# A two-layer graph network on one core: who stores the running sums, when the message sums are copied, and when two boundary tables are read

**Profiler page.** How to read it: one execution, slowest core, us unless ns; L and a number is a source line. 1 busy time by engine, 2 the same in 40 slices (tenths; PEclk the granted TensorE clock), 3 DMA queues, 4 the chain that set the end, 5 groups by cost and what they waited for, 6 DMA issues and landing times.

```text
span 2041.1 us, 39180 instructions
## 1 busy us (share of the span) xinstructions
PE 1545.3 (76%) x7464; PEld 1125.2 (55%) x7464; DVE 1705.2 (84%) x3488; ACT 1326.3 (65%) x3142; POOL 1178.1 (58%) x1196
## 2 busy tenths in 40 slices
PE   4587777777777569648888888888888888888711
PEld 2355454544545365226666666666666666667511
DVE  7888888788879579549999999999999999999752
ACT  1355444454445554139888898998889898989720
POOL 6666666656654000046777777777777777777431
PEclk7799999899899789769999999999999999999955
DMA  6633333333333433422222232222223222222155
GB/s 199 188 77 78 78 78 77 77 69 78 78 77 82 128 101 95 127 72 82 57 60 77 57 82 57 74 65 61 79 58 82 58 77 63 62 78 59 32 160 157
DMA packets 287692, 173.26 MB, mean 85 GB/s; under 512 B 103634, under 2 KB 269424, under 8 KB 287500
## 3 DMA queue, kind: packets, MB, share of 16 engines
q1 hardware_dynamic: 233892, 150.79, 26.0%
q0 software_dynamic: 38240, 9.70, 4.5%
q10 hardware_dynamic: 15466, 11.86, 1.8%
HBM read 104.79 MB, written 68.28 MB: 85 GB/s over the span
## 4 chain that ended last, share of the span: by engine, by line
PE 39%; issue 15%; ACT 15%; SPq 12%; DVE 11%; DMA 7%; POOL 1%; ACTq 1%; DVEq 0%; POOLq 0%
PE psum L1012 10%; PE psum L990 8%; ACT arena L1224 6%; ACT arena L1232 5%; SPq L504 5%; PE psum L970 4%; PE psum L958 4%; PE psum L981 4%; SPq L505 4%; DMA out_dram<-arena 2%; DMA msg_tab<-arena 2%; PE psum L821 2%; DVE arena L1500 1%; PE psum L841 1%; DVE arena L1548 1%
## 5 line engine op out<-in xcount | busy, mean ns | idle before, releaser
L766 POOL DMA_INDIRECT arena<-x_tab,arena x392 | 372.9, 951 | 349.1 <-DMA arena<-in_src_cols_dram 220.2
L735 POOL DMA_INDIRECT arena<-in_x_dram,arena x392 | 403.3, 1029 | 240.2 <-issue 126.0
L776 POOL DMA_INDIRECT ft_tab<-arena x392 | 384.3, 980 | 143.1 <-issue 116.7
L1881 DVE TENSOR_TENSOR arena<-psum,arena 128x512 f32<-128x512 f32 x392 | 268.8, 686 | 63.6 <-PE psum L958 51.8
L1012 PE MATMUL psum<-arena 128*128 128x256 f32 x784 | 217.4, 400 | 121.3 <-ACT arena L1232 121.2
L821 PE MATMUL psum<-w_sb,arena 128*128 128x256 f32 x784 | 217.5, 412 | 70.6 <-DVE arena L1500 67.1
L1906 DVE TENSOR_TENSOR_SCAN arena<-arena,psum 128x256 f32<-128x256 f32 x392 | 246.2, 670 | 0.8 <-PE psum L981 0.8
L1012 PEld LDWEIGHTS psum<-arena 128*128 128x128 f32 x784 | 133.4, 189 | 204.8 <-issue 162.8
L1001 PE MATMUL psum<-arena 128*128 128x256 f32 x784 | 223.1, 387 | 2.3 <-ACT arena L1219 2.3
L990 PE MATMUL psum<-arena 128*128 128x256 f32 x784 | 201.8, 380 | 0.1
L821 PEld LDWEIGHTS psum<-w_sb,arena 128*128 128x128 f32 x784 | 143.9, 199 | 101.9 <-DVE arena L1500 77.4
(11 more groups left out here) (219 smaller groups left out, 3385.6 us busy)
## 6 DMA issues: line engine op xcount, KB each, us to landing
agg_tab<-arena SPq DMA_DIRECT2D x392, 68.0 KB
arena<-flag_tab SPq DMA_DIRECT2D x49, 512.0 KB
arena<-dst_tab SPq DMA_DIRECT2D x49, 512.0 KB
row_tab<-arena SPq DMA_DIRECT2D x784, 4.0 KB
agg_tab<-arena SPq DMA_DIRECT2D x4, 1666.0 KB, 13.1
arena<-agg_tab SPq DMA_DIRECT2D x8, 816.0 KB, 4.9
arena<-in_x_dram SPq DMA_DIRECT2D x50, 128.0 KB, 4.2
arena<-in_x_dram,arena POOLq DMA_INDIRECT x392, 4.4
```

The source lines that it names most:

```text
L735: pool.indirect_dma_start(out=xin[q][:, b, t, :], out_offset=None, in_=x, in_offset=bass.IndirectOffsetOnAxis(ap=src0[q][:, b * CT + t:b * ...
L766: pool.indirect_dma_start(out=rows1[b][:, t, :], out_offset=None, in_=x1_tab, in_offset=bass.IndirectOffsetOnAxis(ap=src1[b][:, t:t + 1], ...
L776: pool.indirect_dma_start(out=ft_tab, out_offset=bass.IndirectOffsetOnAxis(ap=sc1[b][:, t:t + 1], axis=0), in_=fts[b][:, t, :], in_offset= ...
L1881: V.tensor_tensor(En[k % 8][:, t, :, :].rearrange("p m (o i) -> p m o i", i=C), bank[t][0:P, :].rearrange("p (m o i) -> p m o i", m=2, i=C ...
```

**Starting point.**

| | before |
|---|---|
| time, median of 3 runs | 2042.4 us (2038.2 to 2046.61) |
| profiled execution, its own time | 2043.32 us |
| profiled execution, span | 2041.1 us |
| PE, PEld busy | 1545.3 us (76%), 1125.2 us (55%) |
| DVE, ACT, POOL busy | 1705.2 us (84%), 1326.3 us (65%), 1178.1 us (58%) |

**Reference program.**

```python
h = relu(layernorm(x))
# layer 0
hid = silu(edge_attr_8 @ W1 + b1)                       # E x 64
We  = (hid @ W2 + b2).reshape(-1, 16, 16)
msg = einsum('ei,eio->eo', h[src], We)
aggr = segment_sum(msg, dst) / max(count(dst), 1)
x = x + silu(layernorm(aggr + h @ root + bias) * ln_w + ln_b + h)
# layer 1
h  = relu(layernorm(x))
e1 = (edge_attr_16 @ W_msg  + b_msg ).reshape(E, 16, 16) * h[src][:, :, None]
e2 = (edge_attr_16 @ W_attn + b_attn).reshape(E, 16, 16) * h[src][:, :, None]
attn = segment_softmax(e2, dst)                         # per node and channel pair
x = x + segment_sum(e1 * attn, dst).sum(axis=1)
```

**Modification.** In layer 0 a chunk's eight stores of running sums are split: SyncE issues those of the first six tiles (parts 0 and 1), ScalarE those of the last two (part 2), after its copies of the chunk and ahead of its casts and squares. In layer 1 ScalarE's list of a slot begins with the copy of the message sums (`asum`) of the step six back, which stood third. Two of the four boundary tables are read, all but their last group of 112 rows, in slot 188 of 196 of the loop, into memory of their own; after the loop come their last groups and the other two tables. VectorE adds block 0 to x after its work on the first half of the columns and block 1 after the second, rather than both after the second; ScalarE still waits for both halves. GpSimd's gather of boundary messages also waits for ScalarE's last copy of layer 0's inputs.

```diff
+EARLY = 2
+ASIDE = 8 * (STEPS // 8 - 1) + 4
...
-        top1, place[0] = place[0] - 2 * CT * C, base1
-        rows4 = [carve(EP, EG * W).rearrange("p (g w) -> p g w", g=EG) for _ in range(4)]
+        top1 = place[0] - 2 * CT * C
+        rows4 = [carve(EP, EG * W).rearrange("p (g w) -> p g w", g=EG) for _ in range(EARLY)]
+        place[0] = base1
+        rows4 += [carve(EP, EG * W).rearrange("p (g w) -> p g w", g=EG) for _ in range(4 - EARLY)]
...
+        def put(eng, i, q, b, part):
+
+            c = 4 * i + 2 * q + b
+            eng.wait_ge(l0_acc, 8 * c + min(3 * part + 3, CT))
+            for t in range(3 * part, min(3 * part + 3, CT)):
+                row = eng.value_load(row_t[0:1, bass.ds(c * CT + t, 1)], min_val=0, max_val=NJ + T - 1)
+                eng.dma_start(agg_tab[bass.ds(row, 1), :, :].rearrange("a p m -> (a p) m"), acc[b][:, t, :]
+                             ).then_inc(l0_put[b], 16)
...
                 if not first:
-                    for part in range(3):
-                        put(*before(i, q, b), part)
+                    for part in range(2):
+                        put(sp, *before(i, q, b), part)
                 keep_msg(i, q, b)
...
             def slot(i, k):
 
+                if isinstance(i, int) and 8 * i + k == ASIDE:
+                    for q in range(2):
+                        sp.wait_ge(l1_rowd[q], 16 * (ASIDE - 2))
+                    for m in range(min(EARLY, 2)):
+                        sp.dma_start(rows4[m][:, 0:EG - 1, :], ends_of(m, 0, EG - 1)).then_inc(b_early, 16)
...
             for m in range(4):
-                sp.dma_start(rows4[m], row_tab[m, :, :, :].rearrange("t q w -> (t q) w")
-                             .rearrange("(g p) w -> p g w", p=EP)).then_inc(b_in, 16)
+                first = EG - 1 if m < EARLY else 0
+                sp.dma_start(rows4[m][:, first:, :], ends_of(m, first, EG)).then_inc(b_in, 16)
...
             pool.wait_ge(s_zeroed_row, 16)
+            pool.wait_ge(l0_hb, NCH)
...
                 nc.scalar.activation(hb[:, bass.ds(c * NS * C, NS * C)],
                                      hx[q][:, b, CT:, :].rearrange("p t c -> p (t c)"), ACT.Copy).then_inc(l0_hb, 1)
+                if not first:
+                    if isinstance(c, int) and c == 1:
+                        act.wait_ge(s_row, 1)
+                        act.wait_ge(s_zeroed, 64)
+                    put(act, *before(i, q, b), 2)
                 if b == 1:
                     cast(i, q, 1)
...
             def slot(i, k):
+                if valid(i, k - 6):
+                    n, q = 8 * i + k - 6, (k - 6) % 2
+                    act.wait_ge(l1_F, n + 1)
+                    wait_pos(act, l1_rowa[q], 8 * (n - (k - 6) % 2))
+                    wait_pos(act, l1_Fc, n - 1)
+                    nc.scalar.activation(asum[q], bank[6][0:P, :], ACT.Copy).then_inc(l1_ac, 1)
                 if valid(i, k - 2):
...
                     nc.scalar.activation(both(bank[5][0:P, :]), lnd[q], ACT.Exp, scale=-1.0).then_inc(l1_R, 1)
-                if valid(i, k - 6):
-                    n, q = 8 * i + k - 6, (k - 6) % 2
-                    act.wait_ge(l1_F, n + 1)
-                    wait_pos(act, l1_rowa[q], 8 * (n - (k - 6) % 2))
-                    wait_pos(act, l1_Fc, n - 1)
-                    nc.scalar.activation(asum[q], bank[6][0:P, :], ACT.Copy).then_inc(l1_ac, 1)
...
-            act.wait_ge(b_d, 1)
+            act.wait_ge(b_d, 2)
...
-                ins = V.tensor_tensor(bm_w[:, h, :], bm_m[:, h, :], bm_x[:, h, :], ALU.subtract)
-            ins.then_inc(b_d, 1)
-            add_x1(0)
-            add_x1(1)
+                V.tensor_tensor(bm_w[:, h, :], bm_m[:, h, :], bm_x[:, h, :], ALU.subtract).then_inc(b_d, 1)
+                add_x1(h)
```

More of the change, by code:

```diff
@@ L256, in gnn_kernel @@
         assert place[0] <= base1 + 10 * ENDS
-        assert 4 * EG * W <= 10 * ENDS
+        assert (4 - EARLY) * EG * W <= 10 * ENDS
         psum = ctx.enter_context(nc.psum_tensor("psum", [128, 8 * 512], F32))
@@ L380, in gnn_kernel @@
         b_in = sem("b_in")
+        b_early = sem("b_early")
         b_row = sem("b_row")
@@ L463, in chunks_of, with before @@
             return 1 if isinstance(i, int) and 2 * i + q == PAIRS - 1 else 2
+        def put(eng, i, q, b, part):
[5 more added lines that the diff above has]
+                             ).then_inc(l0_put[b], 16)
+        def before(i, q, b):
+            return (i, q, b - 1) if b else (i, 0, 1) if q else (i - 1, 1, 1)
         @block.sync
@@ L497, in load_split @@
                              ).then_inc(sp_in, 16)
[L499 to L506, removed]
             def keep_msg(i, q, b):
@@ L513, in keep_msg @@
                              ).then_inc(l0_kept[b], 16)
-            def before(i, q, b):
-                return (i, q, b - 1) if b else (i, 0, 1) if q else (i - 1, 1, 1)
             def after(i, q, b, n):
@@ L587, in _ @@
             for part in range(3):
-                put((NCH - 1) // 4, (NCH - 1) // 2 % 2, (NCH - 1) % 2, part)
+                put(sp, (NCH - 1) // 4, (NCH - 1) // 2 % 2, (NCH - 1) % 2, part)
             sp.wait_ge(l0_put[0], 128 * (NCH // 2 + 1))
@@ L654, in rows_of, with ends_of @@
                 return row_tab[m, bass.ds(16 * i + 2 * k, 2), :, :].rearrange("t q w -> q t w")
+            def ends_of(m, lo_, hi_):
+                return row_tab[m, :, :, :].rearrange("t q w -> (t q) w").rearrange("(g p) w -> p g w", p=EP)[:, lo_:hi_, :]
             def slot(i, k):
+                if isinstance(i, int) and 8 * i + k == ASIDE:
[3 more added lines that the diff above has]
+                        sp.dma_start(rows4[m][:, 0:EG - 1, :], ends_of(m, 0, EG - 1)).then_inc(b_early, 16)
+                    if EARLY > 2:
+                        for q in range(2):
+                            sp.wait_ge(l1_rowl[q], 8 * (ASIDE - 4))
+                        sp.dma_start(rows4[2][:, 0:EG - 1, :], ends_of(2, 0, EG - 1)).then_inc(b_early, 16)
                 if valid(i, k - 6):
@@ L1273, in _ @@
             run_slots(act, slot)
+            act.wait_ge(b_early, 16 * EARLY)
             act.wait_ge(b_in, 64)
@@ L1948, in _ @@
             run_slots(dve, slot, ch, LINKS1)
-            dve.wait_ge(b_in, 64)
-            V.tensor_tensor(rows4[0], rows4[0], rows4[1], ALU.subtract).then_inc(b_row, 1)
             V.tensor_scalar(bm_nf, live_e[:, :], 2.0, -1.0, ALU.mult, ALU.add)
@@ L1956, in _ @@
             link(V.tensor_scalar(bm_sf, bm_sf, BIG, None, ALU.mult))
+            dve.wait_ge(b_early, 16 * EARLY)
+            V.tensor_tensor(rows4[0][:, 0:EG - 1, :], rows4[0][:, 0:EG - 1, :], rows4[1][:, 0:EG - 1, :], ALU.subtract)
+            dve.wait_ge(b_in, 64)
+            V.tensor_tensor(rows4[0][:, EG - 1:, :], rows4[0][:, EG - 1:, :], rows4[1][:, EG - 1:, :], ALU.subtract
+                            ).then_inc(b_row, 1)
             dve.wait_ge(b_Tc, 12)
```

**Outcome.** The edit saved 3.2% of the run time.

| | before | after |
|---|---|---|
| time, median of 4 runs | 2040.3 us (2037.99 to 2046.61) | 1975.41 us (1973.4 to 1976.79) |
| ratio, 95% interval | | 0.9676 [0.9651, 0.9702] |
| profiled execution, span | 2041.1 us | 1973.1 us |
| DVE, ACT, POOL busy in the span | 84%, 65%, 58% | 86%, 68%, 60% |

What follows compares the result with a forecast made beforehand. It took SyncE's issue to bound layer 0, TensorE's wait for copied sums, with GpSimd close behind, layer 1, and table reads the end. Savings of 45 + 28 + 10 = 83 us gave 1959 us, 8 chances in 10 between 1915 and 2005.

Steps and rivals of the forecast that it cites:

- Layer 0 bound by SyncE's issue: Layer 0: eight stores of running sums hold SyncE 8.71 us; moving two to ScalarE was to save 45 us in all.
- the balance per pair of chunks: Layer 0: 2.4 us of SyncE's time freed per chunk, VectorE losing about 2.5 us per pair, leaving some 1.8 us per pair.
- The way to a slower kernel: Layer 0 grows 30 us from ScalarE's late stores, layer 1 gives only 10 us: 2055 us; slower had chance 0.06.
- Layer 1's wait of 121 us for the copied sums: Layer 1: TensorE's last product of a step waits 0.62 us in 196 steps; copied first, that goes, counted as 28 us.
- GpSimd as the one limit: Layer 1: GpSimd's scatters and gathers take 992 us of a loop of about 1036 us, leaving 28 us rather than 121.
- 10 us after the loop: After the loop: half the tables read early saves about 5 us, adding to x after the first half 5 us more.

**Why the prediction was right in sum and wrong in two terms.**

The prediction added up 83 us less: 45 from layer 0, 28 from layer 1, 10 from the end of the kernel. The kernel became 66 us faster by the ratio (3.24% of 2040.3), and the main cause is layer 1: with only the copy of the message sums moved to the head of ScalarE's list, so that TensorE's last product of a step no longer waits for it, the kernel took 2001.6 us against 2042.2, 40.5 us less. With only layer 0's stores moved it took 2022.7 us, 19.5 us less. So layer 0 was taken for more than twice what it gave and layer 1 for some 12 us too little, and that these two errors partly cancelled is luck. The rest, about 6 us by difference and 10.8 us in the traces, falls to the end of the kernel, which had no run of its own; single runs lie up to 6.3 us from the median of their kernel, and differences of a few us are not told apart by them.

- **Layer 0 bound by SyncE's issue, 45 us to be had: the bound was right, the size was not.** SyncE's six stores take 6.3 us instead of 8.7 for eight, and its backlog is gone. Layer 0 became 22.7 us shorter, with 3.4 us lost again behind it. The failed step is the balance per pair of chunks. The prediction set 4.8 us of SyncE's time against 2.5 us of new waiting for ScalarE and kept 1.8 (the difference is 2.3; for the other 0.5 it gave no reason). VectorE, which paces layer 0 once SyncE does not, had only 81.3 us in 22 pairs, 3.7 us each, of waits for message stores and for TensorE to give back, and its wait for ScalarE's squares rose from 8.6 to 70.5 us, 2.8 us each. What is left, 0.9 us per pair, agrees with the measured 26.3 to 25.5 us. The time saved on an engine is worth no more than the waits that it ends elsewhere.
- **What the two stores cost on ScalarE.** With the squares put ahead of the two stores the kernel took 1941.2 us, 34 us less than as changed, and the wait fell to 37.6 us. So the stores cost 32.9 us of waiting, 1.5 us per pair where the prediction took 2.5. The other 29 us of the new wait, 1.3 us per pair, are a term that the prediction did not have: with its other waits gone VectorE comes to the squares before ScalarE has them, even with the two stores behind them. What holds ScalarE up then was not tried; the stores of the pair's other chunk still come earlier in its list. The way to a slower kernel that the prediction named, 3 us per pair more of this wait than the 2.5 taken, did not come, as the whole wait grew by 2.8; its terms, 30 us more and 10 less, give 2062 us from 2042, or 2052 with the 10 us of the end, and not its 2055.
- **Moving issues to another engine.** The Trainium skill says in "DMA: Bandwidth & Descriptors", section "Issuing engines are not separate DMA queues", that starting DMAs from several engines only saves the time that a sequencer takes to start them, which is usually small beside the transfer. The trace agrees that this time is what moved. In layer 0 it mattered: 1.2 us per store with its register load set the pace, and ScalarE pays for two of them now, standing 31.6 us in all before the 23 instructions that form the squares, where it did not stand in the kernel before.
- **Layer 1's wait of 121 us for the copied sums would go, but GpSimd would leave only 28 us: right in mechanism, too small by 10.** TensorE's wait at the last product of a step went from 121.3 to 2.2 us, and the loop became 37.9 us shorter, although TensorE now waits 99.2 us at another product for ScalarE's copy of the transposed maxima. GpSimd went nearly full: in 1000 to 1800 us, 608.1 us of work and 188.8 us between issues, 796.9 of 800; before, it had 20.6 us of other waits there. The step that failed is the size of the bound: the prediction set 992 us of work and issue time, as fixed, against a loop of 1036 us, and took 28 of the 44 us between them without a reason. No row gives 1036 us: from its first product to its last the loop took 1054.3 us. Nor was the issue time fixed: between these two products it fell from 241.4 to 231.1 us, besides GpSimd's other waits, which fell from 67.7 to 40.6 us.
- **GpSimd as the one limit: incomplete.** VectorE reached its limit at the same place, busy 773.7 of 800 us. One GpSimd scatter less per chunk took 1974.1 us, half of VectorE's last reduction 1973.4 us, both together 1958.4 us, against 1975.4. Either engine holds layer 1 where it is. With both cuts neither is full, and what limits the loop then stays open.
- **Occupancy as a sign of the limit.** The Trainium skill says in "Perfetto Trace Analysis", section "Identifying the Most-Contended Engine", that for Vector, Scalar and GPSIMD the occupancy tells the bottleneck. For VectorE, the fullest of the three at 97%, this agrees with the runs. But GpSimd is busy 76% (608.1 of 800 us), ScalarE 93%, and the runs show GpSimd, not ScalarE, beside VectorE at the limit: the 0.3 us between its instructions have to be counted as its own time. The measurement decides.
- **10 us after the loop: right in size.** The traces show 10.8 us: the subtraction of two tables comes 5.0 us sooner after the loop, the first addition to x another 7.1 us sooner after that (5.3 us of it is the work on the second half of the columns, which the addition no longer stands behind), and nearly all of it reaches the end, since the output blocks follow one another from there. This was read from the traces alone.

**What to carry to other kernels.**

When work is moved from a saturated queue to an engine that works in order, look for what stands behind it in that engine's list and who waits for it: here two stores that stood ahead of the squares cost 34 us. Price the relief by the waits that it ends on the next engine, not by the time that it frees. And where cutting one engine's work gives nothing, cut the next fullest with it before calling either innocent.

**What the runs showed of the hardware.**

In layer 1 an indirect DMA held GpSimd for 0.95 to 0.98 us and was followed by about 0.3 us before the next, in the kernels before and after and with one scatter less, whether GpSimd was the limit or not: 1.27 us for each 128 rows was its pace there. The gathers of layer 0 took longer, 1.03 us before and 1.06 us after. A reduction on VectorE of 128x512 took 0.68 us; with only 8 of each 16 addends read, 128x256, it took 0.41.
